# A state-space layer with routed experts: the loop over six of its eight blocks written out

## The chip, the cores and the metric

One core of one Trainium2 chip runs the kernel. The metric is the device time of one execution in microseconds (us). Lower is better. The core has five instruction streams that run side by side and wait for one another by semaphores: PE (TensorE, matrix products), DVE (VectorE), ACT (ScalarE), POOL (GpSimd) and SP (SyncE). SP computes nothing here: it issues nearly all transfers (DMAs) between main memory and the on-chip memories.

## The reference

The input x has 2 sequences of 1024 tokens with 256 channels. The layer normalises it once (xn) and adds two branches to it:

```python
xn = _layernorm(x, axis=-1)
x = x + attn_ref(xn, ...) + ffn_ref(xn, ...)

def step(h, inp):                      # attn: a scan over the tokens, state (256, 64)
    dt, b, xt, c = inp
    dA = jnp.exp(dt[:, :, None] * A)
    h = dA * h + dt[:, :, None] * b[:, None, :] * xt[:, :, None]
    y = jnp.einsum('bdn,bn->bd', h, c)
    return (h, y)

h = jnp.einsum('th,ehi->tei', x2d, w1_experts)      # ffn: 64 experts, 6 per token
a = relu2(h) * route_w[:, :, None]
routed = jnp.einsum('tei,eih->th', a, w2_experts)   # plus a shared expert
```

The kernel does not run each expert over all tokens. It sorts the token rows by expert into tiles of 128 rows, runs each tile through the one expert that its map names, and gathers the results again.

## The kernel before

**Tiling of the scan.** The 256 channels are cut into 8 blocks (`BLK`) of 32, and each block into 32 steps (`SL`): 16 pairs of channels for each of the 2 sequences. A step is one tile of 128 partitions (2 channels x 64 states) by 1024 tokens. For every step:

- SP loads packed rows of dt and g (`load_sub`, tile PK, L383, once in 4 steps). For every second step it also loads g spread over 64 partitions by two transfers (`load_g`, tile X, L391).
- PE spreads dt into two banks of ps (`bcast_dt`, L1113). It does so only when the scan two steps earlier has freed the banks.
- ACT turns that into the decay with one Exp (`decay`, L674).
- The input term U is g times B. It comes from POOL for three steps out of four (L577) and from DVE for the fourth, in two halves (`product`, L933).
- DVE runs the scan itself (L949) into H.
- PE reduces H with C (`y_rows`, L1102) in the steps that `YPART` names. ACT copies the result to YS (L681), and SP stores it (`store_group`, L443, two transfers for every 8 steps).

**The experts.** Blocks 1 to 6 also carry the routed experts (`moe` is true there). Every two steps, which the text calls a pair, handle one pair of row tiles; the first 15 pairs of a block begin one each. For each:

- SP reads two expert numbers from the map `emap` into registers and loads the weights of these two experts (`load_weights`, tile WE, L428 and L431).
- SP loads the rows of the pair after (`load_inputs`, XG, L423) and stores the finished rows of two pairs ago (yg_d from YO, L481).
- PE transposes the rows (L1179), multiplies by the first weights (L1171) and by the second (L1198). ACT applies the activation between them and copies out.

**The order of the work.** Each engine has one hand-ordered stream. It is made by a function `body(it, moe)` of that engine that goes through the 32 steps of block `it`. Block 0 and block 7 are written out: `it` is then a number, and every address and every value that a semaphore is waited for is a constant in the instruction. Blocks 1 to 6 are one copy of `body` inside a hardware loop (`Fori`) on each of the five engines, six times through. There `it` is a register. Addresses that depend on the block, and the values that semaphores are waited for, are worked out by register instructions in the engine's own stream. At the end of the body each engine steps the register, compares it and branches back. The loops stand at L490 (SP), L597 (POOL), L721 (ACT), L979 (DVE) and L1209 (PE). They meet at nothing but the semaphores.

Of the kernel before, what the change touches and what calls it, by code (L numbers as in the profile page):

```python
# [32 lines left out]
BLK = 8  # L33
# [4 lines left out]
PRE = 1  # L38
# [20 lines left out]
def state_space_and_experts(nc, x, xprojT, dtT, vecs, A_l, outT, gateT, gbias, w_up, w_down, w_exp, out):  # L59
# [5 lines left out]
    with ctx:  # L65
# [248 lines left out]
        def beyond(it, c):  # L314
# [7 lines left out]
                + [("dpre", q, "act") for q in range(4)] + [("C", q, "dve") for q in range(2)]  # L322
                + [("prefix", q, "dve") for q in range(4)] + [("dt", q, "dve") for q in range(8)])
        JN = {(k, q): n for n, (k, q, _) in enumerate(JOBS)}

        def job_bank(n):
# [11 lines left out]
        def evac_no(n):  # L338

            return sum(1 for _, _, c in JOBS[:n + 1] if c == JOBS[n][2])  # L340
# [3 lines left out]
        def _(sp):  # L344
# [77 lines left out]
            def load_inputs(m, par):  # L422
                sp.dma_start(XG[:, par, :, :],  # L423
                             xg_d[bass.ds(m * 2 * P, 2 * P), :].rearrange("(u p) d -> p u d", p=P))\
                    .then_inc(s_mx[par], 16)
# [61 lines left out]
            load_inputs(0, 0)  # L487
            load_weights(0, 0)
            load_inputs(1, 1)
            with sp.Fori(PRE, BLK - 1) as it:  # L490
                body(it, True)

            sp.dma_start(XN[:, :, :], xs_d.rearrange("(k p) d -> p k d", p=P)).then_inc(x_again, 16)
# [26 lines left out]
        def _(pool):  # L520
# [45 lines left out]
            def body(it):  # L566
                for s in range(SL):
                    c = s + GLEAD
                    if not beyond(it, c) and on_gpsimd(it, c):
                        rows = gslot[dma_slot(c)] if g_rows_dma(it, c) else GS[:, act_slot(c), :]  # L570
                        if g_rows_dma(it, c):
                            pool.wait_ge(s_gs[dma_slot(c)], (by_dma(it, c) - dma_slot(c)) * 32 // NGS + 32)
                        else:
                            pool.wait_ge(g_copied, 2 * by_act(it, c) + 2)
                        pool.wait_ge(scan_done, it * SL + c - 3)
                        b = c // PAIRS % NBATCH
                        nc.gpsimd.tensor_tensor(U[:, c % 4, :], rows, B2[:, b * L:(b + 1) * L],  # L577
                                                ALU.mult).then_inc(u_pool, 1)
# [15 lines left out]
                    add_shared(TT - 4, TT)  # L594
            for it in range(PRE):
                body(it)
            with pool.Fori(PRE, BLK - 1) as it:  # L597
                body(it)
            body(BLK - 1)

# [13 lines left out]
        def _(act):  # L614
# [68 lines left out]
            def body(it, moe):  # L683
                for s in range(SL):
                    if not beyond(it, s + DLEAD):
                        decay(it, s + DLEAD)
                    i = s // 2
                    m = (it - PRE) * MPI + i
                    if moe and s % 2 == 0 and i >= 2:
                        outputs(it, m - 2, i - 2)  # L690
                    if moe and s % 2 == 0 and 1 <= i <= MPI:
                        act.wait_ge(moe_L1, m)
                        nc.scalar.activation(RL[:, :, :], ps[:, 4, 0:2 * P].rearrange("p (u t) -> p u t", u=2), ACT.Relu)\  # L693
                            .then_inc(moe_relu, 1)
                        act.wait_ge(moe_relu, m)
                        act.wait_ge(moe_L2, m)
                        nc.scalar.activation(AS[:, :, :], RL[:, :, :], ACT.Square).then_inc(moe_sq, 1)
                    if moe and s % 2 == 0 and i < MPI:
                        act.wait_ge(moe_T, m + 1)
                        nc.scalar.copy(XT[:, :, :, :].rearrange("p u k t -> p (u k t)"), ps[:, 6, :]).then_inc(moe_xT, 1)  # L700
                    for k, c in copies(it, s):
                        act.wait_ge(ga_bcast, 2 * by_act(it, c) + k + 1)
                        if k == 0 and not (isinstance(it, int) and it * SL + c - 8 < NPRE):
                            act.wait_ge(u_pool, by_gpsimd(it, c - 8) + 3)
                        nc.scalar.copy(GS[:, act_slot(c), 512 * k:512 * k + 512], ps[:, 5, :]).then_inc(g_copied, 1)  # L705
                    if moe and s == SL - 1:
                        outputs(it, m - 1, MPI - 1)
                    if s % GRP == 5:
                        evac_group(it * 4 + s // GRP - 1, (s // GRP - 1) % 2)
# [8 lines left out]
                decay(0, c)  # L718
            for it in range(PRE):
                body(it, False)  # L720
            with act.Fori(PRE, BLK - 1) as it:  # L721
                body(it, True)
            body(BLK - 1, False)
            evac_group(BLK * 4 - 1, 1)
# [3 lines left out]
        def _(dve):  # L728
# [223 lines left out]
            def body(it, moe):  # L952
                for s in range(SL):
                    scan(it, s)
                    if not beyond(it, s + 1) and half_g(it, s + 1):
                        product(it, s + 1, 1)
                    if not beyond(it, s + ULEAD) and not on_gpsimd(it, s + ULEAD):
                        product(it, s + ULEAD, 0)
                    if isinstance(it, int) and it == BLK - 1 and s >= COMB:

                        for n in range(TT * TOPK * (s - COMB) // (SL - COMB), TT * TOPK * (s - COMB + 1) // (SL - COMB)):
                            combine(n)
# [13 lines left out]
                product(0, c, 0)  # L976
            for it in range(PRE):
                body(it, False)
            with dve.Fori(PRE, BLK - 1) as it:  # L979
                body(it, True)  # L980
            body(BLK - 1, False)

# [21 lines left out]
        def _(pe):  # L1004
            mm = nc.tensor.matmul

            def shared_step(s):
# [15 lines left out]
                else:  # L1023
# [4 lines left out]
                    ins.then_inc(sh_mm, 1)  # L1028

            for n, (kind, q, _) in enumerate(JOBS):  # L1030
                if (kind, q) == ("prefix", 0):
                    pe.wait_ge(wsh_in, 32)
# [173 lines left out]
                bcast_g(0, c, 0)  # L1206
            for it in range(PRE):
                body(it, False)
            with pe.Fori(PRE, BLK - 1) as it:  # L1209
                body(it, True)  # L1210
            body(BLK - 1, False)
            y_rows(BLK * 4 - 1, SL - GRP, 0, 16)
# [48 lines left out]
```

## Time and profile before

| | us |
|---|---|
| median of 3 runs (1138.52 to 1142.11) | 1138.73 |
| the profiled execution | 1138.92 |
| its span | 1137.1 |
| DVE busy, 842 instructions | 928.0 (82%) |
| PE busy | 769.5 (68%) |
| POOL busy, 391 instructions | 576.2 (51%) |
| ACT busy, 847 instructions | 565.9 (50%) |

The profiled execution took 1138.92 us, of which the span from first to last instruction is 1137.1 us; 1.8 us lie around it. Block 0 starts its scans at 227.8 us, the loop's first scan starts at 336.3 us, and block 7's first scan at 944.7 us. So the part that the change touches is some 608 us of the 1137. Register, branch and DMA-issuing instructions are not counted as busy, so SP has no busy time in the profile: how full its stream is must be read from the order of its instructions in time. In the rows, SPq, DVEq and so on are the instruction streams of the engines, and PEldq is PE's.

### The profile page before, as it was taken

Reading aid. Unit: us, or ns where it says so; the run is one execution under the profiler, and the core shown is the slowest. Engines: PE = TensorE matmul, PEld = TensorE weight load, DVE = VectorE, ACT = ScalarE, POOL = GpSimd, SP = SyncE. Lnnn points to the kernel's source line nnn. Section 1 sums busy time; section 2 is a strip of 40 time slices with the busy share of each in tenths; the row PEclk is TensorE's granted clock in tenths of the full one; section 3 lists DMA queues with packets and bytes.
Section 4 is the critical chain, followed back from the end, with each engine's and each line's share of the span. In section 5 each row is a group of like instructions: output and inputs, shape, how many; then the busy total and the mean of one; then the engine's idle time right before and its main releaser. Section 6 shows DMA issues by size and latency. Waiting matters only on the chain. (4 is left out here: it accounts for less than half of the span.)

```text
span 1137.1 us, 21513 instructions
## 1 busy us (share of the span) xinstructions
PE 769.5 (68%) x6824; PEld 483.2 (42%) x6824; DVE 928.0 (82%) x842; ACT 565.9 (50%) x847; POOL 576.2 (51%) x391
## 2 busy tenths in 40 slices
PE   1776861035559877988788697978878897433335
PEld 1734441002226554655556465645645563111124
DVE  6579975899999876978787698778878788999973
ACT  0213245533347765866676576757766675222100
POOL 4002067776036464646564465555655457577720
PEclk9689986555558998998889799889899897555558
DMA  9991026843138998999899989979988999333332
GB/s 342 340 341 36 0 87 217 284 160 106 37 83 243 252 273 219 270 255 274 205 274 252 222 254 262 271 211 263 269 254 228 258 269 273 90 104 101 97 92 102
DMA packets 190415, 232.22 MB, mean 204 GB/s; under 512 B 51169, under 2 KB 146786, under 8 KB 190050
## 3 DMA queue, kind: packets, MB, share of 16 engines
q1 hardware_dynamic: 181090, 205.61, 63.3%
q0 software_dynamic: 9216, 25.18, 7.1%
q8 instruction: 66, 1.08, 0.4%
q14 instruction: 43, 0.35, 0.1%
HBM read 153.52 MB, written 77.07 MB: 203 GB/s over the span
## 5 line engine op out<-in xcount | busy, mean ns | idle before, releaser
L949 DVE TENSOR_TENSOR_SCAN H<-ps,U 128x1024 f32<-128x1024 f32 x256 | 582.1, 2284 | 74.9 <-ACT ps L674 72.1
L674 ACT ACTIVATE ps<-ps,Acur 128x1024 f32<-128x1024 f32 x256 | 279.1, 1091 | 263.9 <-PE ps L1113 263.7
L577 POOL TENSOR_TENSOR U<-X,B 128x1024 f32<-128x1024 f32 x100 | 237.4, 2374 | 309.3 <-DMA X<-g_d 210.9
L1113 PE MATMUL ps<-PK,sel 24*128 24x512 bf16 x824 | 162.1, 461 | 222.7 <-DVE H L949 119.1
L1102 PE MATMUL ps<-H,CB 128*32 128x128 f32 x4096 | 244.1, 396 | 8.3 <-DVE H L949 5.7
L1102 PEld LDWEIGHTS ps<-H,CB 128*32 128x32 f32 x4096 | 148.1, 133 | 88.8 <-issue 33.5
L1113 PEld LDWEIGHTS ps<-PK,sel 24*128 24x128 bf16 x824 | 42.8, 94 | 333.8 <-issue 282.6
L1171 PE MATMUL ps<-XT,WE 128*128 128x128 f32 x720 | 107.3, 296 | 42.3 <-DMA WE<-w_exp_dram 41.9
L577 POOL TENSOR_TENSOR U<-GS,B 128x1024 f32<-128x1024 f32 x50 | 118.6, 2372 | 11.9 <-DVE H L949 7.9
L1171 PEld LDWEIGHTS ps<-XT,WE 128*128 128x128 f32 x720 | 98.6, 206 | 60.4 <-issue 41.0
L608 POOL DMA_INDIRECT WE<-yg_d,slot x96 | 93.8, 977 | 40.4 <-issue 22.6
L563 POOL DMA_INDIRECT xg_d<-XN,slot x96 | 98.5, 1026 | 30.5 <-issue 28.8
L1198 PE MATMUL ps<-WE,AS 128*128 128x256 f32 x360 | 102.5, 407 | 0.9 <-ACT XT L700 0.9
L933 DVE TENSOR_TENSOR U<-ps,B 128x512 f32<-128x512 f32 x98 | 66.0, 673 | 39.4 <-PE ps L1113 39.4
L1179 PE MATMUL ps<-ident,XG 128*128 128x128 f32 x360 | 65.0, 310 | 15.7 <-DMA XG<-xg_d 14.1
L928 DVE TENSOR_TENSOR U<-ps,B 128x1024 f32<-128x1024 f32 x57 | 68.6, 1203 | 7.8 <-PE ps L1113 7.7
L1198 PEld LDWEIGHTS ps<-WE,AS 128*128 128x128 f32 x360 | 61.4, 190 | 27.2 <-issue 21.1
L693 ACT ACTIVATE RL<-ps 128x256 f32<-128x256 f32 x90 | 34.7, 386 | 70.5 <-PE ps L1171 70.5
L584 POOL TENSOR_TENSOR X<-RL,X 128x256 f32<-128x256 f32 x8 | 8.0, 994 | 114.9 <-ACT RL L649 114.8
L705 ACT COPY GS<-ps 128x512 f32<-128x512 f32 x100 | 59.9, 599 | 0.5 <-PE ps L1113 0.5
L700 ACT COPY XT<-ps 128x512 f32<-128x512 f32 x90 | 52.0, 577 | 12.1 <-PE ps L1179 11.7
L1179 PEld LDWEIGHTS ps<-ident,XG 128*128 128x128 f32 x360 | 44.7, 157 | 24.8 <-issue 20.8
(146 smaller groups left out, 651.5 us busy)
## 6 DMA issues: line engine op xcount, KB each, us to landing
X<-g_d SPq DMA_DIRECT2D x200, 256.0 KB, 5.3
WE<-w_exp_dram SPq DMA_DIRECT2D x182, 256.0 KB, 4.0
xg_d<-CB SPq DMA_DIRECT2D x23, 1024.0 KB, 11.3
XG<-xg_d SPq DMA_DIRECT2D x92, 256.0 KB, 5.2
yg_d<-YO SPq DMA_DIRECT2D x90, 256.0 KB, 5.4
PK<-pk_d SPq DMA_DIRECT2D x64, 128.0 KB, 4.6
pk_d<-GS SPq DMA_DIRECT2D x16, 256.0 KB, 4.0
X<-x_dram SPq DMA_DIRECT2D x4, 512.0 KB, 5.6
```

Of the source, the lines that this page charges most:

```text
L563: pool.indirect_dma_start(xg_d, bass.IndirectOffsetOnAxis(ap=slot[:, k, t:t + 1].bitcast(u32), axis=0), XN[:, t, :], None).then_inc(scatte ...
L577: nc.gpsimd.tensor_tensor(U[:, c % 4, :], rows, B2[:, b * L:(b + 1) * L], ALU.mult).then_inc(u_pool, 1)
L608: pool.indirect_dma_start(row(n), None, yg_d, bass.IndirectOffsetOnAxis(ap=slot[:, k, t:t + 1].bitcast(u32), axis=0))\
L674: nc.scalar.activation(a_tile(c), a_tile(c), ACT.Exp, scale=Acur[:, b, pair:pair + 1]).then_inc(a_ready, 1)
L928: V.tensor_tensor(U[:, c % 4, :].rearrange("p (a c) -> p a c", a=2), ps[:, 4:6, :], B2[:, b * L:(b + 1) * L].rearrange("p (a c) -> p a c", ...
L933: V.tensor_tensor(U[:, c % 4, 512 * k:512 * k + 512], ps[:, 4, :], B2[:, b * L + 512 * k:b * L + 512 * k + 512], ALU.mult).then_inc(g_used, 1)
L949: V.tensor_tensor_scan(H[:, (s // GRP % 2) * GRP + s % GRP, :], a_tile(s), U[:, s % 4, :], 0.0, ALU.mult, ALU.add).then_inc(scan_done, 1)
L1102: ins = mm(o, CB[:, b, 16 * j + i, :], hb[:, :, :, 16 * j + i], start=(i == 0), stop=(i == 15))
L1113: return mm(ps[:, bank, :], sel[32 * g:32 * g + ROWS, c % SUB, :], PK[32 * g:32 * g + ROWS, c // SUB % NPK, :], start=True, stop=True)
L1171: ins = mm(ps[:, 4, u * P:(u + 1) * P], W1[:, (i - 1) % MBUF, u, k, :], XT[:, u, k, :], start=(k == 0), stop=(k == 1))
L1179: ins = nc.tensor.transpose(ps[:, 6, n * P:(n + 1) * P], XG[:, i % MBUF, n // 2, n % 2 * P:(n % 2 + 1) * P], ident[:, :])
L1198: ins = mm(ps[:, 6, u * D:(u + 1) * D], AS[:, u, :], W2[:, par, u, :], start=True, stop=True)
```

## The change

The five `Fori` loops become ordinary loops that are run when the program is written. Each engine now has eight copies of its block one behind the other, and `it` is a number in all of them.

```diff
-            with sp.Fori(PRE, BLK - 1) as it:
+            for it in range(PRE, BLK - 1):
                 body(it, True)
...
-            with pool.Fori(PRE, BLK - 1) as it:
+            for it in range(PRE, BLK - 1):
                 body(it)
...
-            with act.Fori(PRE, BLK - 1) as it:
+            for it in range(PRE, BLK - 1):
                 body(it, True)
...
-            with dve.Fori(PRE, BLK - 1) as it:
+            for it in range(PRE, BLK - 1):
                 body(it, True)
...
-            with pe.Fori(PRE, BLK - 1) as it:
+            for it in range(PRE, BLK - 1):
                 body(it, True)
```

On SP, in the middle of the loop body, this is the stretch from the last expert weights of a pair to the end of the next load of g. Before (ISA and REGISTER_ALU are register instructions and waits on a register's value):

```order
L431 ISA
L431 DMA WE<-w_exp_dram 128x512
L423 ISA [waits moe_T]
L423 DMA XG<-xg_d 128x2x256
L481 ISA [waits moe_out]
L481 DMA yg_d<-YO 128x2x256
L462 REGISTER_ALU [waits xs_stored]
L391 ISA [waits u_pool]
L391 DMA X<-g_d 64x1024
L391 ISA
L391 DMA X<-g_d 64x1024
```

and now:

```order
L431 ISA
L431 DMA WE<-w_exp_dram 128x512
L423 DMA XG<-xg_d 128x2x256 [waits moe_T]
L481 DMA yg_d<-YO 128x2x256 [waits moe_out]
L391 DMA X<-g_d 64x1024 [waits u_pool,xs_stored]
L391 DMA X<-g_d 64x1024
```

The transfers and their order are the same; the waits now sit in the transfers, and only the weights, whose address is an expert number read at run time, keep their register instructions. The reading of the expert numbers, right after it, was:

```order
L428 ISA [waits moe_L2]
L428 TENSOR_LOAD emap
L428 ISA x3
L428 TENSOR_LOAD emap
L428 ISA x2
```

and is now (the last row is the first register instruction of the weights' load):

```order
L428 TENSOR_LOAD emap [waits moe_L2]
L428 ISA x2
L428 TENSOR_LOAD emap
L428 ISA x2
L431 ISA
```

Two of the six register instructions of a pair are gone. On PE, the end of the body was:

```order
L1142 REGISTER_ALU [waits parts_loaded1]
L1113 MATMUL ps<-PK,sel 128x512 [waits g_copied]
L1198 MATMUL ps<-WE,AS 128x256 [waits moe_xT,moe_sq]
L1198 MATMUL ps<-WE,AS 128x256
L1209 REGISTER_ALU
L1209 COMPARE_AND_BRANCH
```

and the same place between blocks 1 and 2 is now:

```order
L1113 MATMUL ps<-PK,sel 128x512 [waits g_copied,parts_loaded1]
L1198 MATMUL ps<-WE,AS 128x256 [waits moe_xT,moe_sq]
L1198 MATMUL ps<-WE,AS 128x256
L1113 MATMUL ps<-PK,sel 128x512 [waits scan_done,parts_loaded0]
L1113 MATMUL ps<-PK,sel 128x512
L1179 MATMUL ps<-ident,XG 128x128 [waits moe_out,moe_loaded0]
```

The branch is gone, and the first matmuls of the next block follow at once. No matmul, activation, vector operation or transfer is added, dropped or reordered on any engine.

## Rows read from the trace of the kernel before

**Rows 1.** Waits between engines, 337 to 945 us: total us, times, longest us.
```profile
POOL U L577 <- DMA X<-g_d: 207.3, 65, 7.5
...
DVE H L949 <- ACT ps L674: 72.1, 125, 5.9
...
PE ps L1171 <- DMA WE<-w_exp_dram: 41.9, 26, 3.8
...
PE ps L1113 <- issue: 26.1, 5, 6.3
```

**Rows 2.** Waits of SP's stream, 337 to 945 us, the whole answer.
```profile
SPq L481 <- ACT YO L715: 0.8, 2, 0.4
```

**Rows 3.** Timeline of SP, 400.5 to 413 us: start, us, what.
```profile
400.87 0.90 SPq L431 DMA_DIRECT2D WE<-w_exp_dram  x2
401.99 0.38 SPq L423 DMA_DIRECT2D XG<-xg_d  x1
402.47 0.41 SPq L481 DMA_DIRECT2D yg_d<-YO  x1
403.08 0.61 SPq L383 DMA_DIRECT2D PK<-pk_d  x1
403.95 1.15 SPq L391 DMA_DIRECT2D X<-g_d  x2
```

**Rows 4.** Timeline of SP, 460 to 465 us.
```profile
461.26 1.20 SPq L391 DMA_DIRECT2D X<-g_d  x2
462.66 1.62 SPq L443 DMA_DIRECT2D ys_d<-YS  x2
```

**Rows 5.** Timeline of SP in written-out code, 318 to 337 us.
```profile
320.75 0.56 SPq L383 DMA_DIRECT2D PK<-pk_d  x1
321.36 2.52 SPq L391 DMA_DIRECT2D X<-g_d  x4
334.87 1.37 SPq L443 DMA_DIRECT2D ys_d<-YS  x2
336.29 0.62 SPq L423 DMA_DIRECT2D XG<-xg_d  x1
```

**Rows 6.** SP's register instructions of line 428, 444 to 530 us: ns min/median/max.
```profile
L428 SPq FUSED_REGOPS  x56: 37/108/164, 446.4 to 526.6; - x56
```

**Rows 7.** PE's branch at L1209: ns min/median/max, first and last start.
```profile
L1209 PEldq COMPARE_BRANCH  x6: 82/5532/7076, 435.0 to 946.4; - x6
```

**Rows 8.** SP's loop instructions at L490, the same columns.
```profile
L490 SPq FUSED_REGOPS  x6: 41/41/47, 340.0 to 852.9; - x6
...
L490 SPq COMPARE_BRANCH  x6: 48/58/63, 439.4 to 950.1; - x6
```

**Rows 9.** Timeline of SP round the first back edge, 437 to 446 us.
```profile
436.80 2.48 SPq L481 DMA_DIRECT2D yg_d<-YO  x2
443.17 0.59 SPq L378 DMA_DIRECT2D Acur<-Aneg  x1
```

**Rows 10.** Timeline of SP round the fifth back edge, 846 to 854 us.
```profile
846.76 1.49 SPq L481 DMA_DIRECT2D yg_d<-YO  x2
853.13 0.60 SPq L378 DMA_DIRECT2D Acur<-Aneg  x1
```

**Rows 11.** Timeline of DVE behind the first back edge.
```profile
443.96 2.29 DVE L949 TENSOR_TENSOR_SCAN H<-ps,U 128x1024 f32<-128x1024 f32 x1 [5.80 <-ACT ps L674]
```

**Rows 12.** Stretches: from:to, us, busy by engine, PE clock, DMA share, GB/s.
```profile
336.00:944.00 608.00, 510.07 (x5075) 336.00 (x5074) 494.40 (x288) 420.03 (x670) 341.51 (x146) 0.91 0.91 251
385.00:432.00 47.00, 38.61 (x408) 25.42 (x409) 37.19 (x22) 31.75 (x52) 27.02 (x12) 0.96 0.93 264
450.00:464.00 14.00, 13.49 (x140) 9.08 (x140) 13.31 (x9) 11.73 (x21) 8.23 (x4) 1.00 0.96 269
```

**Rows 13.** Timeline of DVE, 452 to 475 us, four pairs apart.
```profile
452.85 4.47 DVE L949 TENSOR_TENSOR_SCAN H<-ps,U 128x1024 f32<-128x1024 f32 x2
...
474.10 2.29 DVE L949 TENSOR_TENSOR_SCAN H<-ps,U 128x1024 f32<-128x1024 f32 x1 [0.18 <-ACT ps L674]
```

## The prediction, made before the changed kernel had run

> **What bounds the kernel now.** I read the views in this order: the waits between engines, the waits of SP's own stream, SP's timeline, the branches, and last the DMA share by stretch. The page alone suggests DVE, which is busy 82% of the span. The waits say otherwise. Inside the loop DVE stands idle 72.1 us for ACT's decay, PE 41.9 us for expert weights, and POOL 207.3 us for the spread rows of g [rows 1]. The last two wait for transfers. A transfer is late either because the DMA engines are full or because it was issued late, so the next view is the issuer. In 608 us SP waited for a semaphore 0.8 us in all [rows 2]. Its timeline shows one issue on the heels of the other with only register instructions between [rows 3]: the weights end at 401.77, XG starts at 401.99, yg_d at 402.47, PK at 403.08, X at 403.95. An engine that never waits is the one that the others wait for. So I take SP's stream as what sets the pace of blocks 1 to 6: from its first loop instruction at 340.0 to its last branch at 950.1, 610.1 us for 6 x 16 pairs [rows 8].
>
> The second bound is close. Over the loop the DMA engines are busy 91% at 251 GB/s [rows 12], which is 608 x 0.251 = 152.6 MB. In stretches without a back edge they run at 264 and 269 GB/s with shares of 0.93 and 0.96 [rows 12].
>
> The third thing is the back edge. On PE the branch takes 5.5 us in the median and up to 7.1 us; only the last of the six, which falls through, takes 0.08 us [rows 7]. On SP the branch is short in the record, but the next issue comes late: the last yg_d ends at 436.80 + 2.48 = 439.28 and the next transfer starts at 443.17, 3.89 us later [rows 9]; at the fifth edge it is 853.13 - 848.25 = 4.88 us [rows 10]. The five such gaps run from 3.6 to 4.9 us, with a mean of 4.1. DVE behind the first edge is idle 5.80 us [rows 11]. PE waits for "issue", which is nothing that the profile shows, 26.1 us in five pieces [rows 1], one for each edge.
>
> **The change part by part.** What the engines compute and move is the same, so every term is sequencer time.
>
> *The five back edges.* SP's share is 5 x (4.1 - 0.05) = 20 us; 0.05 us is the step from one issue to the next in written-out code (320.75 + 0.56 to 321.36) [rows 5]. PE's own stop of 5 to 7 us [rows 7] lies beside it: SP stops while PE stands still, so the two are not added. PE's 26 us is the other end for this term. What is late next, once the edge is gone, is SP itself.
>
> *SP's register instructions.* I price each group of transfers from the end of the one before to its own end, in the loop [rows 3, 4] and written out [rows 5].
>
> - X, two transfers: 403.95 + 1.15 - 403.69 = 1.41 us in the loop. Written out, four take 321.36 + 2.52 - 321.31 = 2.57, so 1.29 for two. The gain is 0.12 to 0.13 per pair: each written-out issue is itself longer (0.6 against 0.5), which eats most of what the register instructions give back.
> - PK: 0.81 against 0.61 us, once in two pairs: 0.10 per pair.
> - ys_d: 462.66 + 1.62 - 462.46 = 1.82 against 1.37 + 0.05 = 1.42, once in four pairs: 0.10 per pair.
> - XG: 0.60 in the loop, and 0.62 + 0.05 = 0.67 written out: a loss of 0.07.
> - yg_d: 402.88 - 402.37 = 0.51 in the loop, and nowhere written out. The bounds are 0.46, if only the register move goes, and 0.67, if it behaves like XG, whose tile has the same shape. XG is the nearest row, so I take a loss of 0.12.
> - Expert numbers: two of four register instructions go. The shortest takes 0.04 and the median 0.11 us [rows 6], and each brings about 0.05 us between instructions. I take 0.18.
> - The weights keep theirs: 0.
>
> The sum is 0.13 + 0.10 + 0.10 + 0.18 - 0.07 - 0.12 = 0.32 us per pair, x 96 = 31 us. The bounds are 0.27 (26 us) and 0.49 (47 us, if XG and yg_d lose nothing).
>
> *Register instructions of PE, ACT, DVE and POOL.* None of these sets the pace while SP does. I take nothing. Their gain shows only if SP and the DMA engines cease to bind.
>
> *Code that must be fetched.* DVE, ACT and POOL ran a short body six times, and their branches cost nothing visible; now they run new code throughout. PE and SP, whose bodies are the long ones, pay at the branch, which says that they read their code anew in each pass already. I take nothing; the price if this is wrong is a rival below.
>
> *Sum.* SP alone: 610 - 20 - 31 = 559 us, a gain of 51. But 152.6 MB in 557 us is 274 GB/s, and no stretch that I quote reached that. At 269 GB/s the bytes take 567 us, at 264 GB/s 578 us, against 608 now. The 264 stretch still contains idle time of the DMA engines, since SP fed it late, so I take the upper of the two: the gain is 40 us and the DMA engines take over as the bound for the last 11. Against the profiled execution, 1138.9 - 40 = 1099 us; the median of the runs is 0.2 us lower, so nothing changes.
>
> The Trainium skill speaks against the second term. SP issues the two X transfers in 1.41 us and never waits [rows 2, 3], so the issue of transfers is the pace here. "DMA: Bandwidth & Descriptors", section "Issuing engines are not separate DMA queues", says that the time a sequencer needs to start a DMA is usually small beside the DMA itself. By that rule the register instructions would be worth nothing and the sum would be the edges alone, the first rival; the waits of SP's stream make me side with the trace.
>
> **The rivals.**
>
> *A, the edges only.* The DMA engines are the bound already, or the transfers behind SP take back what the register instructions give, and only the stops go. For it: shares of 0.93 and 0.96 [rows 12]. Against it: a full DMA queue would make SP's later semaphores late, and SP does not wait [rows 2]. The gain is 20 to 26 us: 1113 to 1119, say 1117.
>
> *B, deeper.* The DMA engines can do more than 269 GB/s when fed, and SP's stream drops to its own 559 us or, if XG and yg_d cost no more written out, lower still. The floor is then the chain of DVE, PE and ACT: where no transfer is late, four pairs take 474.10 - 452.85 = 21.25 us, 5.31 each [rows 13], so 96 take 510 us. That is a gain of 98, and 1041 as the end of this side; SP's own bounds give 1138.9 - 46 to - 67, so 1072 to 1093, say 1080.
>
> *C, slower: starved of code.* Written-out code makes ACT, DVE and POOL fetch what they had at hand. If such a fetch stops an engine for as long as the branch stops PE (5.5 us [rows 7]), it costs more than it brings. The page has 847, 842 and 391 instructions on ACT, DVE and POOL, some three quarters of them in the six blocks: 1560. If one in 128 of them brings such a stop (an assumption), that is 12 x 5.5 = 66 us, less the 51 gained: 1154. It decides the case from a stop of about 4 us. Against it: PE, the engine with by far the most code in the body, waits for "issue" five times in 608 us, at the edges alone as its longest group has it [rows 1], and SP runs through its long body without a stop in between [rows 2, 3]. "Runtime: NRT & Kernel Launch" of the Trainium skill, section "Instruction fetch mechanics", has the fetch run ahead in order and only a taken branch to code outside the window stop; by that rule C gives 0 and the edges go whole. The rows of PE's branch agree with its second half; no row before shows DVE, ACT or POOL for long in new code beside full DMA engines.
>
> *D, nothing.* The six blocks end where some other resource lets them, and the stops only move. It would need a bound of 608 us that no view shows: about 1139.
>
> **How the numbers follow.** The forecast (1093 to 1108, SP faster and then the DMA engines) has 0.52, A (to 1120) 0.22, B 0.16, C 0.05, D 0.05. The predicted time is 1099. The range that holds 8 in 10 is the forecast with A and the upper half of B: 1083 to 1119. What a measurement can tell from no change is about 0.3%, 3.4 us. Faster: 0.91, same 0.04, slower 0.05.
>
> **What would show it.** Right: the stretch from the first scan of block 1 to the first of block 7 shrinks from 608 to about 568 us; no engine has a stop of 4 us or more every 100 us; PE's wait for issue falls from some 26 us to nearly nothing; the DMA share rises from 0.91 to about 0.97 and the rate to about 269 GB/s; between SP's XG and X issues there is 0.05 us instead of 0.1 to 0.26; SP begins to wait for semaphores. The XG and yg_d issues take 0.6 us. Wrong: SP still never waits and the stretch is 585 us or more (A); stops at the engines that name "issue" outside PE (C); a rate above 275 GB/s (B). The prediction fails as a whole if the DMA share stays at 0.91 with the edges gone, as then neither SP nor the DMA engines were what set the pace.

## The result and the profile after

The changed kernel takes 1075.99 us (median of 10 runs, 1066.21 to 1084.45) against 1138.62 us before. That is 63 us less, where 40 us were forecast. The ratio is 0.9425, with a 95% interval of 0.9388 to 0.9462, 5.8% faster; it is a little below the quotient of the two medians because it leaves out executions in a slower state, of which two at 1084 us are in the median. The measured time lies outside the stated range, below its lower end of 1083. The profiled execution took 1069.53 us with a span of 1067.8 us. The stretch from the first scan of block 1 (337.0 us) to that of block 7 (874.5 us) is 537.5 us long; before it was 608.4 us. So all of the gain lies in the six blocks, 71 us in the profiled executions (that of the changed kernel is one of its quicker ones). Block 0 (108.6 us against 108.5) and block 7 up to its last scan (149.2 against 149.0) are as they were.

The waits between engines in that stretch (total us, times, longest us), beside [rows 1]:

```profile
POOL U L577 <- DMA X<-g_d: 142.2, 58, 5.2
...
DVE H L949 <- ACT ps L674: 34.9, 97, 1.1
...
PE ps L1171 <- DMA WE<-w_exp_dram: 16.0, 17, 3.4
```

DVE stands idle 35 us instead of 72 for the decay, and never longer than 1.1 us at a time. PE waits 16 us for expert weights instead of 42. No wait of PE for "issue" is left in the answer, where there were 26.1 us in five pieces [rows 1]. The waits of SP's own stream, 337 to 875 us, the whole answer, beside [rows 2]:

```profile
SPq L481 <- ACT YO L715: 7.5, 13, 1.2
SPq L383 <- PE ps L1113: 5.5, 11, 1.0
SPq L428 <- PE ps L1198: 0.7, 2, 0.5
SPq L378 <- DVE H L949: 0.6, 2, 0.4
SPq L423 <- PE ps L1179: 0.3, 1, 0.3
```

SP has begun to wait, but 14.6 us of 538 is still little. Its timeline (start, us, what) shows the register instructions gone, beside [rows 3]:

```profile
414.46 0.43 SPq L423 DMA_DIRECT2D XG<-xg_d  x1
414.93 0.47 SPq L481 DMA_DIRECT2D yg_d<-YO  x1
415.51 1.12 SPq L391 DMA_DIRECT2D X<-g_d  x2
```

From the end of the issue of XG to the start of that of yg_d there is 0.04 us (414.89 to 414.93) instead of 0.10 us (402.37 to 402.47 [rows 3]). The 0.11 us ahead of X hold one more instruction of 17 ns, the wait for xs_stored (L462), and not idle time. The stretches (from:to, us, busy by engine, PE clock, DMA share, GB/s), beside [rows 12]:

```profile
337.00:875.00 538.00, 494.55 (x5084) 331.93 (x5081) 493.30 (x289) 418.12 (x670) 343.10 (x145) 0.95 1.04 284
385.00:430.00 45.00, 41.06 (x427) 26.52 (x426) 41.50 (x26) 35.93 (x59) 27.68 (x12) 1.00 1.04 290
```

The busy time of DVE is what it was (493 us against 494); it is packed closer. The DMA engines moved 284 GB/s over the whole stretch and 290 in its middle, where the prediction had stopped at 269. The share adds up the times of all packets, so it can go above 1. PE's granted clock is 0.95 of full speed instead of 0.91; a run below has 0.95 without any gain, so the clock is not what made the kernel faster.

**Where SP's time went.** The stream of SP can be summed line by line: each instruction is charged from the end of the one before it to its own end, in the two stretches between the first scans of block 1 and block 7. Waits of SP are in the lines where they fall.

| SP's lines | before, us | after, us | change | forecast |
|---|---|---|---|---|
| back edge (L490) | 19.8 | 0 | -20 | -20 |
| X (L391, L462) | 148.8 | 130.6 | -18 | -12 |
| PK (L383, L455) | 42.8 | 36.9 | -6 | -10 |
| ys_d (L443, L437) | 44.4 | 37.0 | -7 | -10 |
| expert numbers (L428, L473) | 123.8 | 108.1 | -16 | -17 |
| XG (L423) | 59.8 | 48.3 | -12 | +7 |
| yg_d (L481, L480) | 55.5 | 54.1 | -1 | +12 |
| weights (L431) | 104.0 | 112.5 | +9 | 0 |
| rates (L378) | 9.0 | 9.2 | 0 | 0 |
| sum (forecast: 20 and 96 x 0.32) | 608 | 537 | -71 | -51 |

Each column adds up to its whole stretch because of how it is counted. What tells is that the before column holds only 0.8 us of waits [rows 2]: the rest is instructions and the steps between them. In the after column yg_d holds 7.5 us of waits and PK 5.5 us.

### The profile page after: what moved, and what is told of

Same layout as the page of the kernel before. It is cut to its first block and busy times, and to the rows that moved or that the text cites. A ratio compares the mean times of both kernels' runs of the same rounds, so it can differ in the third digit from the quotient of the medians.

```text
span 1067.8 us, 19357 instructions
## 1 busy us (share of the span) xinstructions
PE 754.4 (71%) x6824; PEld 477.6 (45%) x6824; DVE 925.9 (87%) x842; ACT 563.2 (53%) x847; POOL 577.5 (54%) x391
## 5 line engine op out<-in xcount | busy, mean ns | idle before, releaser
L1113 PE MATMUL ps<-PK,sel 24*128 24x512 bf16 x824 | 159.9, 453 | 206.7 <-DVE H L949 130.3
L1102 PE MATMUL ps<-H,CB 128*32 128x128 f32 x4096 | 241.0, 395 | 5.7 <-DVE H L949 5.7
L1102 PEld LDWEIGHTS ps<-H,CB 128*32 128x32 f32 x4096 | 144.7, 131 | 85.8 <-issue 25.9
L1171 PE MATMUL ps<-XT,WE 128*128 128x128 f32 x720 | 104.7, 292 | 16.2 <-DMA WE<-w_exp_dram 16.0
L1179 PE MATMUL ps<-ident,XG 128*128 128x128 f32 x360 | 60.6, 294 | 6.0 <-ACT YO L715 3.9
L972 DVE SCALAR_TENSOR_TENSOR XN<-WE,wn,XN 128x256 f32<-128x256 f32 x96 | 46.2, 481 | 8.3 <-DVE XN L972 0.9
L715 ACT COPY YO<-ps 128x512 f32<-128x512 f32 x90 | 53.4, 593 | 0.0
```

The costliest lines, as they stand in the source:

```text
L1102: ins = mm(o, CB[:, b, 16 * j + i, :], hb[:, :, :, 16 * j + i], start=(i == 0), stop=(i == 15))
L1113: return mm(ps[:, bank, :], sel[32 * g:32 * g + ROWS, c % SUB, :], PK[32 * g:32 * g + ROWS, c // SUB % NPK, :], start=True, stop=True)
L1171: ins = mm(ps[:, 4, u * P:(u + 1) * P], W1[:, (i - 1) % MBUF, u, k, :], XT[:, u, k, :], start=(k == 0), stop=(k == 1))
L1179: ins = nc.tensor.transpose(ps[:, 6, n * P:(n + 1) * P], XG[:, i % MBUF, n // 2, n % 2 * P:(n % 2 + 1) * P], ident[:, :])
```

## The experiments

Theory 1 was that SP's stream sets the pace of the loop, and that the gain is the time of its register instructions and of its back edges. Theory 2 was that the taken branches, PE's above all, are the gain. A third put it in the register instructions of DVE, ACT and POOL. The rival on the resources was that the DMA engines had been the bound. Every ratio below is against executions of the kernel before that were taken on the same occasion.

**Three blocks a pass.** All five loops stay, with their register arithmetic, but hold three copies of the body:

```diff
-            with sp.Fori(PRE, BLK - 1) as it:
+            with sp.Fori(PRE, PRE + 4, 3) as it:
                 body(it, True)
+                body(it + 1, True)
+                body(it + 2, True)
```

> The loops stay on all five engines with their register arithmetic, but one pass now holds three blocks, so there are two passes and one taken branch back instead of five. Theory 1 (SP's stream sets the pace, and what the written-out program gains is mostly SP's register instructions): only four edges of SP, 4.1 us each, go: 16 to 24 us, about 1117 us (1114 to 1123). Theory 2 (the taken branches and their after-effects are the gain, the register instructions cost little): four fifths of the 63 us go, about 1088 us.

Measured: 1126.24 us, ratio 0.9874 (0.984 to 0.9907), 14 us less. That is theory 1's side: four of five back edges are worth 14 us, or 3.6 us each, and not four fifths of the gain. The time lies 3 us outside the range of theory 1 (1114 to 1123), and the gain a little below the 16 us that SP's gaps of 4.1 us give. Theory 2 falls here as an account of the whole.

**One engine's loop at a time.** Each run writes out the loops of the engines named, by the same edit as the change.

> Only SP is written out; PE, ACT, DVE and POOL keep their loops. Theory 1: SP loses its register instructions (about 50 us) and its own edges, but PE's five stops of 5 to 6 us stay, and SP then waits through them: 1085 to 1100 us. Theory 2: PE's stops stay, so little is gained: above 1125 us.

> Only PE is written out. Theory 1: SP's stream is as long as before, edges included (5 x 4.1 us), since these lay beside PE's: 1130 to 1139 us. Theory 2: PE's stops are what DVE waited for (24 us behind the five edges): about 1113 us.

> ACT, DVE and POOL are written out; SP and PE keep their loops. Theory 1 and theory 2 both: no change, 1136 to 1141 us. A third theory, that register instructions between a semaphore and the work it releases on DVE, ACT and POOL lengthen the chain of scan, spread and decay, expects 0.1 to 0.2 us per step, 20 to 38 us: below 1120 us.

> SP and PE are written out, ACT, DVE and POOL keep their loops. Theory 1 (SP's stream set the pace; with it shorter, PE's five stops are the next thing late): the whole gain of the change, 1070 to 1082 us. The rival, that the loops of ACT, DVE and POOL matter once SP no longer binds, expects 10 us more than the changed kernel, 1086 us or above.

| written out | us | ratio to before | 95% interval |
|---|---|---|---|
| SP | 1098.01 | 0.9655 | 0.9607 to 0.9703 |
| PE | 1137.24 | 0.9996 | 0.9968 to 1.0023 |
| ACT, DVE, POOL | 1138.66 | 0.9991 | 0.9972 to 1.0011 |
| SP and PE | 1075.09 | 0.946 | 0.9387 to 0.9533 |
| all five (the change) | 1075.99 | 0.9425 | 0.9388 to 0.9462 |

SP alone brings about 40 us. PE alone brings nothing, though its five stops go: it then waits longer for the expert weights, 61.0 us instead of 41.9 [rows 1]. Together they bring all. So PE's stops were hidden beside SP's lateness and became a cost only when SP was faster. The waits of PE with SP alone written out show them, and they are longer there than before (26.1 us [rows 1]):

```profile
PE ps L1113 <- issue: 29.5, 5, 7.2
PE ps L1171 <- DMA WE<-w_exp_dram: 16.2, 14, 3.0
```

With PE alone written out SP's whole answer over the loop is one row, as in [rows 2]: a stream without waits. PE's wait for the weights stands under it.

```profile
SPq L481 <- ACT YO L715: 0.8, 2, 0.4
```
```profile
PE ps L1171 <- DMA WE<-w_exp_dram: 61.0, 34, 5.4
```

With ACT, DVE and POOL written out, PE still waits 27.1 us for issue in five pieces. Their loops cost nothing that can be measured: alone to within 3 us, after the others to within the 8 us of that run's interval, and the six blocks take 538.7 us there against 537.5 with all five written out. The third theory is out.

**Half the bytes of the weights.** Only 256 of the 512 columns of each expert are loaded; the second weights are left out, and with them the right routed output. The issues stay, at the same median of 0.352 us in the loop, and 15% of the bytes of a block go (3.9 of 25.4 MB).

```diff
-                    sp.dma_start(WE[:, par, u, :],
-                                 w_exp[bass.ds(es[u], 1)]...
+                    sp.dma_start(WE[:, par, u, 0:2 * INTER],
+                                 w_exp[bass.ds(es[u], 1), :, 0:2 * INTER]...
```

> The looped kernel with only the first weights of each expert loaded (256 of 512 columns; the second weights in the on-chip tile are stale, so the routed output is left wrong). The issues on SP are as many, the bytes of a block fall by about 3.9 MB of 25.4. Theory 1: no change, 1132 to 1140 us, since the issues set the pace. If the DMA engines were the bound before: 608 us of loop x 0.15 = up to 90 us less.

> The same cut of bytes in the written-out kernel. If the DMA engines are a bound there (share 1.04 at 284 GB/s), the lateness of weights and g rows goes and the blocks fall to the 86.5 us that the chain alone takes: 1057 to 1064 us. If SP's stream or the chain is the bound: 1070 to 1078 us.

In the loop: 1139.39 us, ratio 1.0004 (0.9975 to 1.0033). Fewer bytes and no change at all: the DMA engines did not bind the kernel before. They moved only 211 GB/s at a share of 0.76. The weights landed 2.6 us after their issue instead of 4.0 (medians), and PE still waited 54.3 us for them. So what kept PE waiting was when they were issued:

```profile
338.00:946.00 608.00, 505.20 (x5072) 322.73 (x5073) 496.04 (x288) 419.01 (x669) 340.12 (x145) 0.95 0.76 211
```
```profile
PE ps L1171 <- DMA WE<-w_exp_dram: 54.3, 55, 2.8
```

Written out: 1047.36 us, 29 us less than the changed kernel (26 us between the profiled executions). So there the bytes do bind. The time is 10 us below the range expected for this case. That range took the shortest block of the changed kernel, 86.5 us, for what the chain of scan, spread and decay needs. Here the blocks take 85.0 to 85.6 us each, against 86.5 to 93.2 in the changed kernel, and DVE is busy 501.56 of 523 us:

```profile
337.00:860.00 523.00, 486.03 (x5170) 328.06 (x5173) 501.56 (x295) 422.68 (x678) 351.61 (x150) 0.98 0.96 253
```

**An extra read on SP in the written-out kernel.** It adds instructions to SP and next to no bytes.

```diff
                             sp.wait_ge(moe_L2, m + (i == 0))
+                            sp.value_load(emap[0:1, 0:1], min_val=0, max_val=EXPERTS - 1)
                             load_weights(m + 1, (i + 1) % MBUF)
```

> The written-out kernel, with one more read of the expert map into a register on SP in each of the 90 pairs, ahead of the two that are needed; nothing uses it. It moves no bulk data and costs SP about 0.55 us each (a register load of 0.28, two register instructions and the steps between them), 50 us in all. Theory 1: SP has only some 15 us of waits to give, so 25 to 45 us slower, 1100 to 1120 us. The rival, that SP's own time no longer matters when the addresses are constants: 1072 to 1080 us.

Measured: 1101.80 us, 26 us more than the changed kernel (30 us between the profiled executions), as theory 1 has it. The profile's stream has 90 more register loads (28 us), their register instructions (13 us) and steps, about 52 us, while the transfers' issues take 20 us less (343 us instead of 363). Sequencer time on SP therefore still counts after the change, at half its length or a little more. The rest comes out of the time that SP's issues had taken beyond their shortest.

**The stores of expert rows issued by ACT.** The 90 issues of L481 move to ACT's stream at the same place of a pair.

```diff
-                            if j >= 0:
-                                sp.wait_ge(moe_out, m - i + j + 3)
-                                sp.dma_start(yg_d[...], YO[:, j % MBUF, :, :])...
+                            if j >= 0:
+                                act.wait_ge(moe_out, m - i + j + 3)
+                                act.dma_start(yg_d[...], YO[:, j % MBUF, :, :])...
```

> The looped kernel as before, but the 90 stores of expert rows (L481, 256 KB each) are issued by ACT, which stands idle half the time, at the same place of the pair. Bytes, waits on data, register arithmetic of the others and back edges are as before; SP loses 90 issues of 0.42 us with their register move and steps, about 0.51 us each. Theory 1 (SP's stream is the pace of the loop): 46 us less, 1090 to 1105 us. Rival (the register instructions and edges of all engines make the loop slow, not the length of SP's stream): 1130 us or above.

> The same edit on the written-out kernel. If SP's stream still holds the pace there beside the DMA engines: 1050 to 1068 us. If only the DMA engines hold it (share 1.04), a shorter stream on SP brings nothing: 1071 to 1080 us.

In the loop: 1120.09 us, ratio 0.9851 (0.9784 to 0.9918). Faster, as theory 1 has it against its rival, but by 17 to 21 us where 46 were expected. The size was wrong. SP's stream still has next to no waits in the six blocks, 338 to 923 us (the whole answer), and PE's stops are 29.5 us in five pieces:

```profile
SPq L428 <- PE ps L1199: 3.1, 4, 1.3
SPq L443 <- ACT YS L676: 0.9, 2, 0.5
```
```profile
PE ps L1114 <- issue: 29.5, 5, 6.7
```

So SP still sets the pace, and its stream summed by lines shows where the missing time is. Some 55 us left with L481 and L480. Of these 32 us came back: 13 at SP's own back edges (33 us instead of 20), 13 in the expert numbers (137 instead of 124), 4 in the weights. The six blocks take 585 us, 23 us less. The DMA engines moved 282 GB/s in the middle of the stretch, where it was 264 before [rows 12] and is 290 after the change:

```profile
385.00:432.00 47.00, 41.66 (x423) 27.49 (x424) 39.61 (x24) 33.65 (x56) 27.20 (x13) 0.96 1.00 282
```

That the fuller engines made the edges and the register loads longer was not tested by itself. In the written-out kernel the same edit makes things worse: 1088.88 us, 13 us more than the changed kernel, outside both expectations. SP waits 61 us instead of 15, and the transfers take longer to land. The issues of the kernel with the edit (KB each, median us to landing), after those of the changed kernel:

```profile
X<-g_d SPq DMA_DIRECT2D x200, 256.0 KB, 6.2
WE<-w_exp_dram SPq DMA_DIRECT2D x182, 256.0 KB, 5.0
```
```profile
X<-g_d SPq DMA_DIRECT2D x200, 256.0 KB, 8.2
WE<-w_exp_dram SPq DMA_DIRECT2D x182, 256.0 KB, 7.0
```

The bytes are the same and the loads that others wait for land 2 us later. That the stores now press in beside the loads, where SP's stream had kept them in order, is my reading; it was not tested by itself.

**One transfer for the two of L391.** The same bytes, one issue in place of two. POOL's wait for the tile, cut from the lines here, counts one landing instead of two.

```diff
-                for d2 in (1, 0):
-                    sp.dma_start(gslot[dma_slot(c)][d2 * N:(d2 + 1) * N, :],
-                                 g_d[... + d2, 1), b, :].broadcast_to((N, L)))
+                sp.dma_start(gslot[dma_slot(c)],
+                             g_d[..., 2), b, :].unsqueeze(1).broadcast_to((2, N, L)))
```

> The looped kernel as before, but the two transfers of L391 that spread two rows of g over 64 partitions each are one transfer over 128: the same bytes and descriptors, 95 issues fewer on SP in the loop. Theory 1: SP's stream is shorter by about 0.6 us a pair if the single issue takes as long as one of the two, 40 to 55 us in all, back edges stay: 1085 to 1100 us. If the DMA engines were the bound (rival): no change, 1135 us or above. If one issue over 128 partitions takes as long as two over 64, neither is tested; its duration in the profile tells.

> The same edit on the written-out kernel. If SP's stream is still the bound there, another 30 us or more go (below 1050 us); if the chain of scan, spread and decay is next (86.5 us a block where nothing is late), 10 to 18 us (1058 to 1066 us); if the DMA engines bind it, nothing (1072 to 1080 us).

Measured: 1829.03 us in the loop and 1830.05 us written out. Both are 1.6 times as long as before, and the loop no longer matters. Nothing was tested on SP, because the single transfer is another thing for the DMA engines. In the looped one, from 600 to 1000 us:

```profile
600.00:1000.00 400.00, 203.48 (x1634) 136.59 (x1632) 159.87 (x92) 138.80 (x216) 103.20 (x45) 0.68 0.37 118
```
```profile
L390 SPq DMA_DIRECT2D X<-g_d x29: 592/2263/3297, 602.8 to 981.4; - x29
```

The 16 DMA engines are busy 37% of the time at 118 GB/s, yet POOL waits 954 us for these tiles over the whole run and SP is held 2.3 us in the median at each issue. The trace does not name the engine of a packet, but it has the time of each. From 600 to 1000 us exactly two packets are in flight during 56% of the time, most often two of the 4096-byte packets of which X is made. In the kernel before, from 600 to 940 us, it is 16 or more during 66%. So the single transfer, whose outermost dimension has two entries, has two packets in flight at a time. That this dimension is the reason was not tested.

## Why the prediction was wrong

**What bounds the kernel: right.** SP's stream set the pace. It never waits in the loop, SP alone brings 40 us, PE or the other three alone nothing, and a cut of bytes leaves the time at a ratio of 1.0004.

**The back edges: right in size and place.** 20 us were forecast for SP, its own stream lost 19.8, and four of five edges measured 14 us end to end. That PE's stops lie beside SP's was right for the old kernel. "What is late next, once the edge is gone, is SP itself" holds only if both change. With SP alone faster, PE's stops come out and cost 23 us (1098.01 against 1075.09).

**The cap by the DMA engines: this is the step that failed.** "But 152.6 MB in 557 us is 274 GB/s, and no stretch that I quote reached that" took 11 us off the sum and fixed the forecast at 40 us: with this cap no term for SP's stream, however large, could have moved it further. The loop took 538 us at 284 GB/s. The rate of 269 GB/s was seen while SP fed the queues late, so it was a floor of what they can do and not a ceiling. The page of the kernel before showed this already. In its rates by slices of 28 us the 13th to the 33rd lie in the loop, and two of them have 274, which is the rate that the forecast held to be out of reach:

```profile
GB/s 342 340 341 36 0 87 217 284 160 106 37 83 243 252 273 219 270 255 274 205 274 252 222 254 262 271 211 263 269 254 228 258 269 273 90 104 101 97 92 102
```

A bound on DMA does exist, since half the weights' bytes bring 29 us written out, but it lies at or above 284 to 290 GB/s for this mix. Rival B had this mechanism and a chance of 0.16; its time of 1080 us was 4 us from the measured.

**The term for XG and yg_d: failed too.** The prediction took "a loss of 0.07" for XG and "a loss of 0.12" for yg_d per pair, 18 us in all, from one issue of 0.62 us in [rows 5]. That row was the first issue of its kind, and a single one. Written out, the two take less. In the changed kernel, 444 to 530 us (ns min/median/max):

```profile
L423 SPq DMA_DIRECT2D XG<-xg_d x15: 419/433/442, 450.5 to 530.0; - x15
```
```profile
L481 SPq DMA_DIRECT2D yg_d<-YO x15: 460/467/1556, 444.0 to 515.3; - x15
```

A constant address makes the issue 0.05 us longer (it was 0.384 and 0.416), not 0.24. With the register instructions gone, the two lines lost 13 us where the forecast had them gain 18. That is 31 us of error. The bound of 0.49 us a pair, 47 us, is nearest to this case, and the sum did not go there.

Neither error alone accounts for the miss. Without the cap the sum as it stood gives 51 us, or 1088, still above the measured 1076. Without the cap and with the bound of 47 us it gives 20 + 47 = 67 us, or 1072.

The other terms: X gave 6 us more than forecast, PK and ys_d 7 us less together, the expert numbers 1 us less. The weights took 9 us more, at the same median issue (0.356 against 0.352 us) but with more long ones; I put this down to fuller DMA queues, and it was not tested by itself. SP's stream lost 71 us, not 51.

**Registers of the other engines: right.** They were priced at nothing, and the loops of ACT, DVE and POOL measure as nothing.

**The rivals.** A (edges only, 1117) is refuted by three blocks a pass and by SP alone. The rule of the Trainium skill on which it leaned ("DMA: Bandwidth & Descriptors", section "Issuing engines are not separate DMA queues": the time to start a DMA is usually small beside the DMA) did not decide the time here: with their register instructions the issues fill 6.1 us a pair (610.1 us less 20 us of edges, over 96 [rows 8]), more than the 5.3 us of the compute chain [rows 13], however small a single one is beside its landing. C (starved of code) did not happen: the waits for issue on PE's matmuls fell to none, and the answer for the changed loop has none on DVE, ACT or POOL. D is out with the result.

**The signs that were named.** The stretch came to 538 us and not 568. The stops and PE's waits for issue went. SP began to wait, the step between issues fell to 0.04 us, and the rate above 275 GB/s that was named for B appeared. "The XG and yg_d issues take 0.6 us" was wrong, as above.

## What to carry to other kernels

Read the stream that issues transfers like any other engine: if it never waits, and its instructions fill the time from end to end, then its register arithmetic counts in full, though the page gives it no busy time. A stop on an engine that another one hides, like PE's branch here, costs nothing until the hiding engine is sped up, so single edits can measure zero and still be needed. Time taken off a stream can come back in part elsewhere on the same stream, as it did with the stores moved to ACT. Price an instruction from a median of many of its kind, and take the rate of a resource that is fed late for what it is, a lower bound.

## What was not expected of the hardware

- Issues of transfers with a constant address take longer on SP than with the address in a register: 0.596 against 0.492 us for X, 0.433 against 0.384 for XG. For PK (0.583 against 0.630) and ys_d (0.651 against 0.721) it is the other way round. Together with the register instructions before it, each form is cheaper with constants.
- The stop at a taken branch is not a constant. SP's five add up to 20 us before (DMA share 0.91), 16 us with half the weights' bytes (0.76) and 33 us with the stores issued by ACT (0.97). PE's branch took longer when SP was faster: a median of 6.9 us, up to 8.0 us, with SP alone written out (before 5.5 and 7.1 [rows 7]):

```profile
L1209 PEldq COMPARE_BRANCH  x6: 83/6877/7954, 426.6 to 901.3; - x6
```

- ACT, DVE and POOL branch back for at most 0.3 us, and writing them out changes nothing. In this kernel the cost of a loop is with the engines that have long bodies: 462 instructions on SP and some 1850 on PE, against 226, 125 and 63.
- Joining two transfers of 64 rows into one of 2 x 64 made the kernel 1.6 times as long, with two packets in flight most of the time.
